# Attention and ternary FFN block: one exponential per pair of score banks, a new order within each head, and two partial column sums joined by a DMA

### Which function is being tuned?

```python
x = x + layernorm(attention(layernorm(x)))          # 2048 tokens, width 256
x = x + layernorm(ffn(layernorm(x)))                # 256 -> 1024 -> 256, ternary weights
# attention, 16 heads of 128, no mask:
scores = einsum('bhqd,bhkd->bhqk', q, k) / sqrt(128)
probs  = softmax(scores, axis=-1)
values = einsum('bhqk,bhkd->bhkd', probs, v)        # the sum over q: a column sum of probs, times v
out    = values (b, s, 2048) @ w_o
# ffn: w_ternary = clip(round(w / mean|w|), -1, 1); gelu(x @ w1q.T + b1) @ w2q.T + b2
```

### Which lines change?

The first pair of a unit is exponentiated by one instruction, as the second was, so there are two exponentials a unit instead of three, and TensorE waits for whole pairs. At the end of each head but the last, GpSimd issues a DMA that adds `pool_sum` to `dma_sum`; the column sums of these heads then read `dma_sum` and the last two units alone, and ScalarE writes the next `pool_sum` once that DMA has landed. The order of products, scalings, row sums and maxima within a head is changed on TensorE, ScalarE and VectorE, and GpSimd splits the keys' weights of the head after the next one later.

```diff
@@ -50,7 +50,7 @@
     PAIRS = 3
     SUM_SLOT = 3
     BUFS = 7
-    EXPS = 3
+    EXPS = 2
 
     BY_ACT = [0, 2, 4, 6, 8, 10, 12]
     BY_DMA = [1, 3, 5, 7, 9, 11, 13]
@@ -58,6 +58,7 @@
     BY_ACT_LAST, BY_DMA_LAST, BY_PE_LAST = BY_ACT[:6], BY_DMA[:6], [12, 13, 14, 15]
     SCALES = len(BY_ACT)
     ADDS = SCALES - 1
+    DMA_ADDS = SCALES
     RING = 8
 
     def by_act(h):
...
@@ -483,7 +484,7 @@
                 i = BY_DMA.index(u)
                 pool.wait_ge(pool_scaled, SCALES * h + i + 1)
                 if i > 1:
-                    pool.wait_ge(dma_added, 16 * (ADDS * h + i - 1))
+                    pool.wait_ge(dma_added, 16 * (DMA_ADDS * h + i - 1))
                 pool.dma_start(dma_sum[:, :], probs[:, buffer(h, u), :], accum_op=ALU.add).then_inc(dma_added, 16)
 
             def add_scaled(h, u):
@@ -492,19 +493,25 @@
                 need(pool, pool_added, ADDS * h + i - 1)
                 pool.tensor_tensor(pool_sum[:, :], probs[:, buffer(h, u), :], pool_sum[:, :], ALU.add).then_inc(pool_added, 1)
 
+            def add_sums(h):
+                pool.wait_ge(pool_added, ADDS * (h + 1))
+                pool.wait_ge(dma_added, 16 * (DMA_ADDS * (h + 1) - 1))
+                pool.dma_start(dma_sum[:, :], pool_sum[:, :], accum_op=ALU.add).then_inc(dma_added, 16)
+
             def weights(h):
                 if h < LAST:
 
                     need(pool, q_ready, 4 * h)
                     split_queries(h + 1)
-                if h < LAST - 1:
-
-                    need(pool, k_ready, 4 * h + 4)
-                    split_keys(h + 2)
-
                 need(pool, v_ready, 4 * h - 4)
                 need(pool, y_ready, YS * (h - 1))
                 split_value_output(h)
+
+            def later_weights(h):
+                if h < LAST - 1:
+
+                    need(pool, k_ready, 4 * h + 4)
+                    split_keys(h + 2)
 
             def head(h):
...
@@ -517,9 +524,13 @@
                     quantise(m, QP * (i + m), QP, h, i)
                 for u in by_dma(h):
                     scale_unit(h, u)
+                    if u == BY_DMA[1]:
+                        later_weights(h)
                     if u != BY_DMA[0]:
                         add_by_dma(h, u)
                         add_scaled(h, u - 1)
+                if h < LAST:
+                    add_sums(h)
 
             for h in range(HEADS):
                 head(h)
@@ -636,11 +647,9 @@
                     pe.wait_ge(c_row_done, h)
                 else:
 
-                    n, of_pair = divmod(2 * UNITS * h + 2 * r + j - (2 if r == SUM_SLOT + 1 else 3), 2)
-                    if of_pair == 0:
-                        need(pe, exp_done, EXPS * n + bank % 2 + 1)
-                    elif bank % 2 == 0:
-                        need(pe, exp_done, EXPS * n + 3)
+                    of_pair = 2 * UNITS * h + 2 * r + j - (2 if r == SUM_SLOT + 1 else 3)
+                    if bank % 2 == 0:
+                        need(pe, exp_done, of_pair + 1)
                 if bank == 0 and r % 4 == 0:
                     pe.wait_ge(q_lo_done, 4 * h + r // 4 + 1)
                 if r == 0:
...
@@ -662,7 +671,7 @@
                 return sum_rows(bank, ones[:, 0:1], pool_sum, start, stop).then_inc(pool_sum_read, 1)
 
             def sum_dma_adds(h, bank, start, stop=False):
-                pe.wait_ge(dma_added, 16 * (ADDS * h + len(by_dma(h)) - 1))
+                pe.wait_ge(dma_added, 16 * (DMA_ADDS * h + (DMA_ADDS if h < LAST else len(BY_DMA_LAST) - 1)))
                 return sum_rows(bank, ones[:, 0:1], dma_sum, start, stop).then_inc(dma_sum_read, 1)
 
             def sum_unit(h, u, bank, start, stop=False):
@@ -674,7 +683,6 @@
                 pe.wait_ge(exp_done, EXPS * (UNITS * (h + 1) + SUM_SLOT))
                 sum_unit(h, 14, sum_bank, True).then_inc(c_added, 1)
                 sum_unit(h, 15, sum_bank, False).then_inc(c_added, 1)
-                sum_pool_adds(h, sum_bank, False)
                 sum_dma_adds(h, sum_bank, False, True)
 
             def rows_of_output(bank, h, y):
...
@@ -723,41 +731,40 @@
                     keys(h + 1, 0)
                 if r == 2 and bank == 1 and inner:
                     values(h - 1, 0)
-                if r == 3 and bank == 0:
+                if r == 3 and bank == 1:
                     keys(h + 1, 1) if after else last_values(0)
                 if r == SUM_SLOT and bank == 3 and inner:
                     column_sums(h - 1)
-                if r == 4 and bank == 3:
+                if r == 5 and bank == 0:
                     queries(h, 2)
                 if r == 6 and bank == 1 and inner:
                     output(h - 1, 0)
+                if r == 6 and bank == 3 and inner:
                     output(h - 1, 1)
-                if r == 6 and bank == 3 and inner:
+                if r == 7 and bank == 1 and inner:
                     values(h - 1, 1)
-                if r == 7 and bank == 3:
+                if r == 8 and bank == 1:
                     keys(h + 1, 2) if after else last_values(1)
-                if r == 8 and bank == 1 and inner:
+                if r == 9 and bank == 1 and inner:
                     output(h - 1, 2)
-                if r == 9 and bank == 0 and inner:
                     output(h - 1, 3)
-                if r == 10 and bank == 0:
+                if r == 9 and bank == 3:
                     queries(h, 3)
                 if r == 11 and bank == 1 and inner:
                     values(h - 1, 2)
-                if r == 12 and bank == 0:
+                if r == 12 and bank == 1:
                     keys(h + 1, 3) if after else last_values(2)
-                if r == 12 and bank == 3:
+                if r == 13 and bank == 1:
                     if inner:
                         output(h - 1, 4)
+                        output(h - 1, 5)
                     else:
 
                         bank_free("t", 0, 0)
                         pe.wait_ge(abs_done, 2 * FFN_PIECES + 2)
                         pe.matmul(product_space("t", 0, 0)[:, 0:2], ones[:, :], abs_sum[:, :], start=True, stop=True)\
                             .then_inc(scale_ready, 1)
-                if r == 13 and bank == 1 and inner:
-                    output(h - 1, 5)
-                if r == 14 and bank == 0:
+                if r == 13 and bank == 3:
                     queries(h + 1, 0) if after else last_values(3)
                 if r == 14 and bank == 3 and inner:
                     values(h - 1, 3)
...
@@ -927,25 +934,20 @@
                 elif u in BY_ACT:
                     act.wait_ge(pool_added, ADDS * g + BY_ACT.index(u))
                 else:
-                    act.wait_ge(dma_added, 16 * (ADDS * g + BY_DMA.index(u)))
+                    act.wait_ge(dma_added, 16 * (DMA_ADDS * g + BY_DMA.index(u)))
 
             def exp_pair(h, r, j):
                 if j == 0:
                     act.wait_ge(max_ready, UNITS * h + r + 1)
                     buffer_free(h, r)
-                for bank in range(2 - 2 * j):
-                    act.activation(probs[:, buffer(h, r), bank * BANK:(bank + 1) * BANK], score_bank(r, bank), ACT.Exp,
-                                   bias=negmax[:, r % 2:r % 2 + 1], scale=1.0,
-                                   accum_out=rowsum[:, r % 4, bank:bank + 1]).then_inc(exp_done, 1)
-                if j == 1:
-                    act.activation(probs[:, buffer(h, r), PAIR:2 * PAIR], score_pair(r, 1), ACT.Exp,
-                                   bias=negmax[:, r % 2:r % 2 + 1], scale=1.0,
-                                   accum_out=rowsum[:, r % 4, 2:3]).then_inc(exp_done, 1)
+                act.activation(probs[:, buffer(h, r), j * PAIR:(j + 1) * PAIR], score_pair(r, j), ACT.Exp,
+                               bias=negmax[:, r % 2:r % 2 + 1], scale=1.0,
+                               accum_out=rowsum[:, r % 4, j:j + 1]).then_inc(exp_done, 1)
 
             def scale_unit(h, u):
                 act.wait_ge(rinv_ready, sums_of_pair(h, u))
                 if u == BY_ACT[0]:
-                    need(act, pool_sum_read, h)
+                    need(act, dma_added, 16 * DMA_ADDS * h)
                 rows = probs[:, buffer(h, u), :]
                 act.activation(rows if u else pool_sum[:, :], rows, ACT.Copy,
                                scale=rinv[:, u % RING:u % RING + 1]).then_inc(act_scaled, 1)
@@ -964,42 +966,48 @@
                 def product(kind, g, c):
                     {"q": queries, "k": keys, "v": values}[kind](g, c, product_space(kind, g, c))
 
+                product("q", h, 1)
                 for r in range(UNITS):
-                    if r == 0:
-                        product("q", h, 1)
-                    if r == 1 and after:
+                    exp_pair(h, r, 0)
+                    if r == 11 and inner:
+                        product("v", h - 1, 2)
+                    if r == 12:
+                        scale_unit(h, 10)
+                    exp_pair(h, r, 1)
```

(155 more changed lines are left out.)

### What does the profiler show before the change?

One profiled execution on the slowest core, in us unless ns is written; L12 is line 12 of the kernel. 1 busy time (PEld: TensorE's weight loads), 2 busy tenths in 40 slices (PEclk: granted clock), 3 DMA queues, 4 the chain that ended last, 5 costly groups with the idle time before them and its releaser, 6 DMA issues.

```text
span 1294.4 us, 18845 instructions
## 1 busy us (share of the span) xinstructions
PE 1250.7 (97%) x6362; PEld 990.0 (76%) x6362; DVE 1072.0 (83%) x2271; ACT 1011.6 (78%) x1969; POOL 991.7 (77%) x619
## 2 busy tenths in 40 slices
PE   5899999999999999999999999999999999997997
PEld 4667878778787878787787878787877877786997
DVE  7887878888887878788888878787888888787896
ACT  2788888788888878887888888788878888884442
POOL 4489988878787888888787878888887868482554
PEclk9999999999999999999999999999999999998999
DMA  3273646455363645364553636453645536463000
GB/s 114 73 168 79 130 90 123 98 107 112 81 130 67 127 93 111 79 122 101 104 111 82 131 68 125 94 105 84 127 94 103 106 75 130 103 142 115 10 26 33
DMA packets 70087, 128.46 MB, mean 99 GB/s; under 512 B 34732, under 2 KB 55084, under 8 KB 57320
## 3 DMA queue, kind: packets, MB, share of 16 engines
q0 software_dynamic: 14944, 103.82, 39.1%
q1 hardware_dynamic: 55048, 23.46, 7.1%
HBM read 21.23 MB, written 6.41 MB: 21 GB/s over the span
## 4 chain that ended last, share of the span: by engine, by line
PE 73%; ACT 12%; DVE 9%; issue 4%; POOL 1%; DMA 0%; POOLq 0%; ACTq 0%; DVEq 0%
PE ps_s L571 46%; PE ps_x L571 26%; DVE qmax L1134 4%; ACT probs L937 3%; ACT probs L941 3%; ACT probs L950 3%; ACT pool_sum L950 2%; DVE stats L1048 1%; DVE v_lo L1099 1%; DVE acc L1294 1%; ACT v_hi L899 1%; POOL rstd L415 1%; ACT c_row L959 1%; DVE probs L1060 0%; POOL hid_lo L544 0%
## 5 line engine op out<-in xcount | busy, mean ns | idle before, releaser
L1134 DVE TENSOR_REDUCE qmax<-ps_s 128x1 f32<-128x512 f32 x1024 | 684.3, 686 | 147.4 <-PE ps_s L571 145.3
L937 ACT ACTIVATE probs<-ps_s,negmax 128x512 f32<-128x512 f32 x512 | 348.5, 690 | 168.9 <-DVE negmax L1138 168.9
L493 POOL TENSOR_TENSOR pool_sum<-probs,pool_sum 128x2048 f32<-128x2048 f32 x95 | 448.0, 4716 | 33.4 <-ACT probs L950 33.3
L571 PE MATMUL ps_s<-k_hi,q_hi 128*128 128x512 f32 x1024 | 413.1, 403 | 8.7 <-ACT probs L937 5.3
L571 PE MATMUL ps_s<-k_lo,q_hi 128*128 128x512 f32 x1024 | 400.1, 391 | 0.0
L571 PE MATMUL ps_s<-k_hi,q_lo 128*128 128x512 f32 x1024 | 399.8, 390 | 0.0
L941 ACT ACTIVATE probs<-ps_s,negmax 128x1024 f32<-128x1024 f32 x256 | 288.0, 1125 | 0.0
L571 PEld LDWEIGHTS ps_s<-k_hi,q_hi 128*128 128x128 f32 x1024 | 192.1, 188 | 95.2 <-ACT probs L941 34.2
L479 POOL TENSOR_SCALAR probs<-probs,rinv 128x2048 f32<-128x2048 f32 x95 | 192.8, 2029 | 72.4 <-DVE rinv L1148 71.9
L571 PEld LDWEIGHTS ps_s<-k_hi,q_lo 128*128 128x128 f32 x1024 | 192.2, 188 | 41.9
L571 PEld LDWEIGHTS ps_s<-k_lo,q_hi 128*128 128x128 f32 x1024 | 192.7, 188 | 30.6
(11 more groups left out here) (181 smaller groups left out, 2042.2 us busy)
## 6 DMA issues: line engine op xcount, KB each, us to landing
dma_sum<-probs POOLq DMA_DIRECT2D x95, 1024.0 KB, 7.2
w_quantised<-quantised POOLq DMA_DIRECT2D x14, 256.0 KB, 2.7
ffn_raw<-in_w SPq DMA_DIRECT2D x9, 256.0 KB, 4.0
acc<-in_x SPq DMA_DIRECT2D x4, 512.0 KB, 5.4
wq_raw<-in_w_qk SPq DMA_DIRECT2D x16, 128.0 KB, 2.5
wk_raw<-in_w_qk SPq DMA_DIRECT2D x16, 128.0 KB, 2.5
wv_raw<-in_w_v SPq DMA_DIRECT2D x16, 128.0 KB, 2.1
wo_raw<-in_w_o SPq DMA_DIRECT2D x16, 128.0 KB, 2.0
```

The costliest lines, as they stand in the source:

```text
L493: pool.tensor_tensor(pool_sum[:, :], probs[:, buffer(h, u), :], pool_sum[:, :], ALU.add).then_inc(pool_added, 1)
L571: ins = pe.matmul(ps, a, b, start=first and i == 0, stop=last and i == n - 1)
L937: act.activation(probs[:, buffer(h, r), bank * BANK:(bank + 1) * BANK], score_bank(r, bank), ACT.Exp, bias=negmax[:, r % 2:r % 2 + 1], sca ...
L1134: dve.tensor_reduce(qmax[:, r % 2, bank:bank + 1], score_bank(r, bank), AX_X, ALU.max).then_inc(qmax_done, 1)
```

### What were the times without the change?

| | |
|---|---|
| median of 3 runs | 1296.27 us (1294.81 to 1296.38) |
| the profiled execution | 1296.25 us, its span 1294.4 us |
| TensorE busy | 1250.7 us (97%) |
| VectorE busy | 1072.0 us (83%) |
| ScalarE busy | 1011.6 us (78%) |
| GpSimd busy | 991.7 us (77%) |
| score matmuls, 3 x 1024 | 413.1 + 400.1 + 399.8 us |
| exponentials of one bank, x512 | 348.5 us, 690 ns each |
| exponentials of a pair, x256 | 288.0 us, 1125 ns each |
| chain that ended last | TensorE 73%, ScalarE 12%, VectorE 9%, issue 4% |

### What was expected?

The prediction took TensorE to bound the sixteen heads. From 1296.3 us it subtracted 12.9 us of column sums and 6 us of waits, giving 1277 us; it forecast 1278 us, range 1267 to 1293 us.

### Did it help?

New time over old: 1.0605, so slower.

The changed kernel takes 1374.83 us (1373.6 to 1375.42, four runs) against 1296.33 us: 6% slower, ratio 1.0605 with a 95% interval of 1.059 to 1.062. The profiled execution's span is 1373.5 us, at a mean granted clock of 0.967 of full speed.

A forecast was written before the change was run, and what follows sets the result against it.

The forecast's parts named there:

- the list of what the change adds: Between heads: one added item, a DMA add that the next head's column sums wait for, credited with no cost.
- only what leaves TensorE's own stream, or the short waits in it, counts: In the sixteen heads: only removed TensorE work or its short waits change the time; 12.9 and 6 us credited.
- removing one group of column sums gives 0.86 us in fifteen heads: TensorE's column sums over `pool_sum`, dropped in fifteen of sixteen heads: 15 x 0.86 = 12.9 us saved.
- TensorE sets the time: In the sixteen heads, 114 to 1166 us: TensorE is the limit, busy 1047.4 of 1052 us at full clock.
- the better order gives 0.4 us of waits a head: TensorE's score weight loads waiting for exponentials: 0.4 us a head credited, a fifth of 2.0, 6 us in all.
- the joining DMA costs nothing unless it lands as late as the slowest did, after 14.3 us: End of a head: the DMA add lands at about 609.5 us, 3 us ahead of the sums, at no cost.
- the way in which I saw a slower kernel: TensorE waits for later bank release and a late DMA: 2 us a head, 30 us, 1307 us; slower given 0.08.

### Why was the prediction wrong?

The prediction said 1278 us, faster; the kernel became 78 us slower. The main cause is a part of the diff that the sum had no term for: GpSimd's later split of the key weights. SyncE's queue is in program order and has the next key load, which waits for that split, ahead of the store of the column sums. In the head looked at, the store was issued at 673.53 us where ScalarE had written the sums at 667.7. It then took 6.65 us to the next step instead of 1.73, behind three loads and beside an accumulating DMA. VectorE could not add output rows, no product bank came free, TensorE stood for 4.9 us and ran its next twelve matmuls at half speed. That is 7.3 us in such a head, and twelve heads had the wait. Putting the store ahead of the key load in the changed kernel, nothing else, brought 1374.8 down to 1285.5 us. Moving the split alone in the kernel before brought 1296 up to 1413.5 us. Both directions are shown.

The step that failed is the list of what the change adds. It held one item, the joining DMA, and left the moved key split out without a reason, by the premise that only what leaves TensorE's own stream, or the short waits in it, counts. The split is a releaser of another queue, and what stands behind it in that queue is on TensorE's path.

The other terms, judged by the runs:

- The step that removing one group of column sums gives 0.86 us in fifteen heads: the price is right for TensorE's stream, the gain is not there by itself. With the joining DMA as the only change, undisturbed heads stayed at 71.1 us, because behind unit 3's scores the chain runs through VectorE and ScalarE for 12 us, and TensorE's wait for an exponential grew from 0.19 to 1.04 us. The statement "TensorE sets the time", taken from its busy share of 1047 in 1052 us, hid this stretch, which the kernel before has too. Only together with the new order, in which the column sums stand in the chain themselves, does the removal pay. A head takes 70.65 us with the changed kernel's order and no joining DMA, and 69.6 us with both.
- The step that the better order gives 0.4 us of waits a head: with the changed kernel's order, its merged exponentials and the store put ahead of the key load, but with both column sums left on TensorE and the scaling into `pool_sum` behind them, the kernel took 1290.8 us, 0.5 us a head less than before.
- The step that the joining DMA costs nothing unless it lands as late as the slowest did, after 14.3 us: with the store put ahead of the key load in the changed kernel it landed late twice, which cost 7.3 us (part of it at a granted clock of 0.51 behind the stop) and 3.0 us. The prediction had the DMA there 3 us before the sums, as read in one head in the middle. In the worst one GpSimd's last add of the head ended only 6 us before TensorE wanted the sum. The estimate also left out two waits: the DMA's own for the add before it, 1.98 us there, and that of ScalarE, which may not write the next `pool_sum` before the DMA has landed and stood for 5.6 and 2.9 us in these two heads.
- The largest part of the way in which I saw a slower kernel, that TensorE waits because a bank is released by 1.1 us of exponential instead of 0.69, is not what happened. With the store put ahead of the key load, the kernel took 1285.1 us with three exponentials a unit and 1285.5 us with two.

With the store put ahead of the key load, the rest of the change is worth 10.4 us (0.8%). The undisturbed head shortened by 1.5 us, where the prediction had 1.3. That the two figures are close is luck: apart, the terms gave nothing and 0.5 us, and only in the new order did the removal pay. Over fifteen heads 1.5 us is 23 us, of which the late landings and the longer part behind the last head took about half. Why that last part grew was not looked for.

### What carries over to other kernels?

When a diff moves work on one engine, list every semaphore that this work releases, and for each waiter read what stands behind it in the same queue: a DMA queue in program order turns a harmless delay of a prefetch into a delay of everything after it. Put transfers that someone waits for ahead of prefetches that have a whole head of time. In a stretch in which the chain of waits runs through another engine, work taken off the busiest one gives nothing. So read the chain through the very place that the change shortens, and read a slack from the worst head rather than a typical one.

### What did the runs show of the hardware?

- A store of 8 KB and the load that waits for it were issued 1.73 us apart in a head where no other DMA was under way. They were 6.62 to 6.65 us apart when the store was issued right behind three loads of 128 KB and beside an accumulating DMA of 1 MB, in one head of the kernel with the joining DMA and one of the kernel without it. What each of the two did was not separated.
- A wait of TensorE of 4.94 us was followed by twelve matmuls at a start every 0.43 us, against 0.23 us, with a granted clock of 0.59 over those 7 us. A third of what this wait cost (2.4 of 7.3 us) came after it had ended.
- Taking 0.86 us of matmuls off an engine that was busy 99.6% of the time (1047 of 1052 us) left the head at 71.1 us, because a chain of 12 us through two other engines stood beside them.
